# The token stage of an attention and feed-forward kernel in another order

## The edit

VectorE computes the first shift and the second group's variances before it waits for the constants, and the constants are loaded ahead of token groups 2 and 3. Turns and copies of tokens move up in the lists of TensorE, ScalarE and VectorE, key copies and low parts move down. GpSimd does both token roots before the keys, and of each group first the rotation of the keys and then the root of the latents. The queries of unit 0 are rotated by VectorE, in a buffer of their own (`rope_d`). Unit 1 is projected in step 0 and turned in step 3 of the first pair, where it was projected before the first score and turned in step 0.

```diff
--- before.py
+++ after.py
@@ -114,9 +114,14 @@
 
     def sides(p, k):
 
-        return [(what, j) for what, j in side[k]
-                if (p < PAIRS - 1 or what != "absorb" and (what not in ("project", "turn_query") or j < UNITS))
-                and (p > 0 or j >= 0)]
+        found = [(what, j) for what, j in side[k]
+                 if (p < PAIRS - 1 or what != "absorb" and (what not in ("project", "turn_query") or j < UNITS))
+                 and (p > 0 or j >= 0)]
+        if p == 0 and k == 0:
+            found = [("project", 1)]
+        elif p == 0 and k == 3:
+            found = [("turn_query", 1)]
+        return found
 
     def finishes(p, k):
 
@@ -186,6 +191,7 @@
         w_f = wo_T[:, :, :].rearrange("p k (t c) -> p k t c", t=2)
         kT_hi = sb("kT_hi", [P, S], F32R)
         kT_lo = sb("kT_lo", [P, S], F32R)
+        rope_d = sb("rope_d", [P, 4, 2, 2, ROPE // 2], F32)
         prob = sb("prob", [P, PROB_SLOTS, 1024], F32)
         prob16 = sb("prob16", [P, SPLIT_RING * 2 * P], F16)
         v_hi = sb("v_hi", [P, NT, C + 1], F16)
@@ -323,12 +329,12 @@
 
             for part in range(4):
                 load_key_weights(0, part)
-            for g in range(2, 4):
-                sp.dma_start(x_in[:, 4 * g:4 * g + 4], x_v[g]).then_inc(s[f"x_in{g}"], 16)
             sp.dma_start(wscale[:, 0:C], kv_norm_w.partition_broadcast(P)).then_inc(s["const_in"], 16)
             for half_ in range(2):
                 sp.dma_start(wcol[half_ * C:(half_ + 1) * C, :],
                              kv_norm_w.rearrange("(p a) -> p a", a=1)).then_inc(s["const_in"], 16)
+            for g in range(2, 4):
+                sp.dma_start(x_in[:, 4 * g:4 * g + 4], x_v[g]).then_inc(s[f"x_in{g}"], 16)
             sp.dma_start(cos_sb[:, :, :], cos_table.rearrange("(t p) f -> p t f", p=P)).then_inc(s["table_in"], 16)
             sp.dma_start(sin_sb[:, :, :], sin_table.rearrange("(t p) f -> p t f", p=P)).then_inc(s["table_in"], 16)
             sp.wait_ge(s["pad_ok"], 1)
@@ -517,18 +523,10 @@
 
             pool.wait_ge(s["table_in"], 32)
             token_roots(2)
-            latent_roots(0)
-            rope_keys(0, chained)
             token_roots(3)
-            latent_roots(1)
-            rope_keys(1, chained)
-            latent_roots(2)
-            rope_group(0, small_tile(0), 1, chained)
-            pool.wait_ge(s["roped"], 1)
-            rope_keys(2, chained)
-            latent_roots(3)
-            rope_keys(3, chained)
-            rope_group(1, small_tile(1), 2, chained)
+            for g in range(4):
+                rope_keys(g, chained)
+                latent_roots(g)
 
             def split_map(q):
 
@@ -553,6 +551,8 @@
                             scale(r, p * UNITS + j, chained)
                     for what, i in sides(p, k):
                         if what == "project":
+                            if p == 0 and i == 2:
+                                pool.wait_ge(s["roped"], 2)
                             rope_group(i % 2, small_tile(p * UNITS + i), p * UNITS + i + 1, chained)
                         elif what == "absorb":
                             split_w(p + 2)
@@ -768,32 +768,31 @@
             absorb()
 
             turn_x(0)
+            turn_x(1)
             latents(0)
-            turn_x(1)
             turn_latents(0)
             latents(1)
             turn_x(2)
             turn_latents(1)
             turn_keys(0)
             latents(2)
+            turn_x(3)
             pe.wait_ge(s["w_split"], 1)
             project(0)
             turn_latents(2)
             turn_keys(1)
-            turn_x(3)
             latents(3)
             pe.wait_ge(s["roped"], 1)
             turn_query(0)
+            turn_latents(3)
             turn_keys(2)
-            turn_latents(3)
+            pe.wait_ge(s["k_lo_ok"], 3)
             pe.wait_ge(s["q_lo_ok"], 1)
-            project(1)
-            pe.wait_ge(s["k_lo_ok"], 3)
             score(0)
             pe.wait_ge(s["xT_lo_ok"], 4)
             score(1)
 
-            reader = [("qn_ok", 2)]
+            reader = [("q_lo_ok", 1)]
             for p in range(PAIRS):
                 for k in range(STEPS):
                     g = p * STEPS + k
@@ -1090,28 +1089,27 @@
             normalise_tokens(0)
             high_x(0)
             normalise_tokens(1)
+            high_x(1)
             take_turned_latents(0)
-            high_x(1)
+            normalise_tokens(2)
             take_latents(0)
-            normalise_tokens(2)
             take_turned_latents(1)
             high_x(2)
             take_latents(1)
+            normalise_tokens(3)
             high_keys(0)
             high_values(0)
             take_turned_latents(2)
+            high_x(3)
             take_queries(0, 1)
-            normalise_tokens(3)
             take_latents(2)
             high_keys(1)
             high_values(1)
-            high_x(3)
             take_turned_latents(3)
             high_queries(0, 1)
             high_keys(2)
+            take_latents(3)
             high_values(2)
-            take_latents(3)
-            take_queries(1, 2)
             exponentials(0)
 
             def take_side(p, k, what, j):
@@ -1319,20 +1317,20 @@
                               wkva_hi[:, :, :].rearrange("p k c -> p (k c)").bitcast(F32), ALU.subtract)\
                 .then_inc(s["wkva_lo_ok"], 1)
 
+            token_shifts(0)
+            token_variances(1, link)
             dve.wait_ge(s["const_in"], 48)
             dve.wait_ge(s["ones_ok"], 4)
             dve.tensor_scalar(wscale[:, :], wscale[:, :], SCALE, None, ALU.mult).then_inc(s["wscale_ok"], 1)
-            token_shifts(0)
-            token_variances(1, link)
             dve.wait_ge(s["wscale_ok"], 1)
             take_absorbed(1)
             token_shifts(1)
             low_x(0)
             token_variances(2, link)
+            low_x(1)
             token_shifts(2)
-            low_x(1)
+            token_variances(3, link)
             latent_squares(0, link)
-            token_variances(3, link)
             token_shifts(3)
             scale_keys(0)
             low_x(2)
@@ -1340,11 +1338,24 @@
             low_keys(0)
             low_values(0)
             scale_keys(1)
+            low_x(3)
+
+            dve.wait_ge(s["qn_ok"], 1)
+            dve.wait_ge(s["table_in"], 32)
+            two = slice(small_tile(0), NT - small_tile(0), NT - 1 - 2 * small_tile(0))
+            cos = cos_sb[:, two, None, :].to_broadcast([P, 2, 2, ROPE // 2])
+            sin = sin_sb[:, two, None, :].to_broadcast([P, 2, 2, ROPE // 2])
+            even, odd = qn[:, 0, :, :, C:P:2], qn[:, 0, :, :, C + 1:P:2]
+            dve.tensor_tensor(rope_d[:, 0], even, cos, ALU.mult)
+            dve.tensor_tensor(rope_d[:, 1], odd, sin, ALU.mult)
+            dve.tensor_tensor(rope_d[:, 2], even, sin, ALU.mult)
+            link(dve.tensor_tensor(rope_d[:, 3], odd, cos, ALU.mult))
+            dve.tensor_tensor(even, rope_d[:, 0], rope_d[:, 1], ALU.subtract)
+            dve.tensor_tensor(odd, rope_d[:, 2], rope_d[:, 3], ALU.add).then_inc(s["roped"], 1)
+
             latent_squares(2, link)
             low_keys(1)
             low_values(1)
-            scale_keys(2)
-            low_x(3)
 
             def low_queries(slot, n):
                 dve.wait_ge(s["q_hi_ok"], n)
@@ -1378,13 +1389,14 @@
                 dve.reciprocal(inverse[:, r, 0:2], total[:, r]).then_inc(s["inverse_ok"], 1)
 
             low_queries(0, 1)
+            scale_keys(2)
             low_keys(2)
-            low_values(2)
-            latent_squares(3, link)
             dve.wait_ge(s["ident_ok"], 6)
             maxima(0)
+            latent_squares(3, link)
+            low_values(2)
+            maxima(1)
             scale_keys(3)
-            maxima(1)
 
             for p in range(PAIRS):
                 for k in range(STEPS):
```

## What the kernel has to compute

```python
def reference(x, wq, wkv_a, wkv_b, wo, kv_norm_w, ...):
    xn = layernorm(x)                                  # no gain, no bias
    q = (xn @ wq.T).reshape(B, S, 16, 128 + 64)
    q_nope, q_pe = q[..., :128], rope(q[..., 128:])    # pairs rotated by cos, sin
    kv = xn @ wkv_a.T
    kv_lat, k_pe = kv[..., :64], rope(kv[..., 64:])
    q_lat = einsum('bshd,hdc->bshc', q_nope, wkv_b_h[:, :128])
    kv_cache = rmsnorm(kv_lat, kv_norm_w)
    scores = (q_lat @ kv_cache.T + q_pe @ k_pe.T) * SCALE   # causal
    attn = softmax(scores)
    out = (attn @ kv_cache) @ wkv_b_h[:, 128:].T
    x = x + layernorm(out @ wo.T)
    return x + layernorm(ffn(layernorm(x)))            # 704 hidden, int weights
```

## The kernel as it stood

| | before |
|---|---|
| time, median of 3 runs | 1051.47 us (1051.33 to 1053.66) |
| the profiled execution, its time | 1048.37 us |
| its span | 1046.5 us |
| TensorE busy | 976.8 us (93%) |
| VectorE busy | 876.4 us (84%) |
| ScalarE busy | 804.6 us (77%) |
| GpSimd busy | 585.4 us (56%) |

### One profiled run, no edit

One profiled execution on the slowest core, in us unless ns is written; L12 is line 12 of the kernel. 1 busy time (PEld: TensorE's weight loads), 2 busy tenths in 40 slices (PEclk: granted clock), 3 DMA queues, 4 the chain that ended last, 5 costly groups with the idle time before them and its releaser, 6 DMA issues.

```text
span 1046.5 us, 28067 instructions
## 1 busy us (share of the span) xinstructions
PE 976.8 (93%) x10846; PEld 841.7 (80%) x10846; DVE 876.4 (84%) x1647; ACT 804.6 (77%) x1246; POOL 585.4 (56%) x974
## 2 busy tenths in 40 slices
PE   3779999999999999999999999999999977999997
PEld 2579878898889888988988898889888855787775
DVE  4489989998999899989998998999899976656674
ACT  3479889999999889989989999999999954333321
POOL 3546655566556556655565566566556764456522
PEclk9789999999999999999999999999999989999998
DMA  5059989999999999989989998999899972000100
GB/s 124 1 113 218 191 154 187 197 196 178 191 203 180 189 189 200 192 179 204 194 175 184 197 206 170 201 201 176 182 174 203 197 174 72 1 23 19 40 21 20
DMA packets 594193, 159.98 MB, mean 153 GB/s; under 512 B 580880, under 2 KB 593808, under 8 KB 594064
## 3 DMA queue, kind: packets, MB, share of 16 engines
q1 hardware_dynamic: 594064, 158.23, 79.2%
HBM read 13.47 MB, written 2.10 MB: 15 GB/s over the span
## 4 chain that ended last, share of the span: by engine, by line
PE 62%; DVE 23%; POOL 6%; issue 3%; DMA 3%; ACT 2%; SPq 1%; POOLq 0%; DVEq 0%; ACTq 0%
PE scores L734 9%; PE scores L736 8%; PE scores L735 8%; DVE prob L1371 7%; DVE scores L1363 6%; PE latent L760 5%; PE latent L762 4%; PE latent L761 4%; PE shared L641 4%; PE scores L641 3%; PE shared L642 3%; PE shared L643 3%; PE scores L642 2%; PE scores L643 2%; DVE negmax L1366 2%
## 5 line engine op out<-in xcount | busy, mean ns | idle before, releaser
L1371 DVE TENSOR_TENSOR prob<-prob 128x640 f16<-128x640 f32 (+7 forms) x384 | 375.9, 979 | 0.7 <-ACT prob L1002 0.7
L1065 ACT ACTIVATE prob<-scores,negmax 128x640 f32<-128x640 f32 (+7 forms) x384 | 330.7, 861 | 25.2 <-DVE negmax L1366 14.2
L1002 ACT ACTIVATE prob<-prob 128x640 f16<-128x640 f32 (+7 forms) x384 | 310.3, 808 | 26.9 <-DMA probT<-prob 1.5
L734 PE MATMUL scores<-kT_hi,q_hi 128*128 128x512 f32 (+2 forms) x688 | 272.3, 396 | 0.1
L1363 DVE CUSTOM_DVE_ANT_0 scores<-scores,mask 128x640 f32<-128x640 f32 (+7 forms) x256 | 219.6, 858 | 48.0 <-PE scores L736 47.8
L760 PE MATMUL latent<-v_hi,probT 128*128 128x65 f16 x2176 | 243.1, 197 | 5.5 <-ACT raw_out L1002 3.4
L760 PEld LDWEIGHTS latent<-v_hi,probT 128*128 128x128 f16 x2176 | 196.6, 97 | 55.1 <-issue 31.8
L736 PE MATMUL scores<-kT_hi,q_lo 128*128 128x512 f32 (+2 forms) x688 | 240.3, 349 | 0.0
L761 PE MATMUL latent<-v_lo,probT 128*128 128x64 f16 x2176 | 239.6, 192 | 0.0
L735 PE MATMUL scores<-kT_lo,q_hi 128*128 128x512 f32 (+2 forms) x688 | 239.1, 348 | 0.0
L762 PE MATMUL latent<-v_hi,probT 128*128 128x65 f16 x2176 | 238.2, 193 | 0.0
(11 more groups left out here) (193 smaller groups left out, 1813.2 us busy)
## 6 DMA issues: line engine op xcount, KB each, us to landing
probT<-prob SPq DMA_TRANSPOSE x384, 3.7
out_T<-L_attn_x SPq DMA_DIRECT2D x4, 512.0 KB, 5.3
wqn<-L_attn_wq SPq DMA_DIRECT2D x8, 256.0 KB, 3.8
wo_sb<-L_attn_wo SPq DMA_DIRECT2D x16, 128.0 KB, 2.7
x_res<-L_attn_x SPq DMA_DIRECT2D x4, 512.0 KB, 4.0
out<-result SPq DMA_DIRECT2D x8, 256.0 KB, 2.1
wqr<-L_attn_wq SPq DMA_DIRECT2D x16, 64.0 KB, 2.9
w_int<-L_ffn_wq_down SPq DMA_DIRECT2D x2, 352.0 KB, 4.1
```

What stands on the lines that cost most here:

```text
L734: pe.matmul(dst, qh, kh, start=True, stop=False)
L1002: return act.activation(dst, src, ACT.Copy, **kw)
L1065: act.activation(prob[:, g % PROB_SLOTS, 0:w], scores[:, g % SCORE_SLOTS, st["first"]:st["first"] + w], ACT.Exp, bias=negmax[:, r, part:pa ...
L1371: dve.tensor_tensor(split_of(g, 1), prob[:, g % PROB_SLOTS, 0:w], split_of(g, 0), ALU.subtract)\
```

## Expected

TensorE was taken as the limit from the first ten steps of attention on, so early gains shift the rest whole. Gains of 4 + 4 + 2 = 10 us and half a microsecond for keys gave 1041 us, range 1037 to 1045.5.

## On the chip

Run time went down by 0.95%.

| | before | after |
|---|---|---|
| time, median (first timing) | 1052.12 us (4 runs, 1051.33 to 1053.66) | 1042.59 us (4 runs, 1040.76 to 1043.43) |
| ratio, 95% interval | | 0.9905 (0.9887 to 0.9924) |
| time, median (second timing) | 1048.74 us (13 runs, 1046.75 to 1053.71) | 1043.02 us (7 runs, 1040.43 to 1044.86) |
| ratio, 95% interval | | 0.9934 (0.9910 to 0.9957) |
| the profiled execution, its time / span | 1048.37 / 1046.5 us | 1040.76 / 1039.0 us |

The kernel is faster, by 5.7 to 9.5 us as the medians go; the medians of the kernel before lie 3.4 us apart in the two timings. The profiled execution of the kernel before, 1048.37 us, is itself faster than all four of its first timing. The busy times of the engines change by less than 2.5 us each. The gain is idle time at the start: in the first 100 us TensorE is busy for 77.25 us, before the change for 70.59.

The account below looks back on a forecast made before the run.

Parts of the forecast that it names:

- the 10 of the sum: Start of the kernel to the seventh maximum, 69.18 us before: 4 + 4 + 2 = 10 us sooner, at 58 to 60 us.
- Step one: First normalisation, at 13.10 us: VectorE's shift no longer waits 5.01 us behind the small constants, about 4 us sooner.
- Step two: First score, at 52.20 us: VectorE takes unit 0's query rotation off GpSimd, lists reordered; near 44 us, 4 us more.
- Step three: Early scores: unit 1 projected and turned later, its rotation behind scores, removing TensorE's 5.27 us wait; 2 us in the sum.
- The new waits: Score steps: unit 1's queries are needed one step after they are turned, a new wait of 1 to 2 us.
- The half microsecond put down for a shorter backlog of keys: Added to the 10 us at the seventh maximum: half a microsecond for the shorter backlog of keys.
- Step four: Attention from 70 us, TensorE busy 10.00 of 10 us: what is won before shifts the rest of the kernel whole.
- The rival: Early attention: VectorE stalled behind the query's rotation delays keys' low parts, projection and late turn cost over 5.27 us; 1056 us; slower 0.02.

## Review

### Why the prediction was right, and where a step of it was not

The prediction followed the new order with the old durations and gave 1041 us, range 1037 to 1045.5, from a before of 1051.47. Measured were 1042.59 us for 1052.12, and 1043.02 for 1048.74 in a second timing. Direction, range and main mechanism held: the kernel waits less in its first 60 us, and from 100 to 800 us TensorE is busy for 687 of 700 us in both kernels, so that the lead is kept. In two traces of the changed kernel the lead over the trace of the kernel before is 7.69 and 7.34 us at the end of attention, not the 10 of the sum. The time of 1041 us came out closer than this, in the first timing: there the medians differ by 9.5 us, and that part is luck of the executions, as the second timing's 5.7 us shows.

**The main cause** of the gain is that TensorE waits less before attention is in full swing: it reaches the first score at 42.92 us instead of 52.20, and the seventh with two waits of 1.4 us instead of one of 5.27. Three parts were run by themselves. They are told here by the lead at one landmark early in attention, a small subtraction that GpSimd does once for each unit, the second time at 86.84 us before the change and at 79.13 and 79.25 in two traces behind it. The constants alone, loaded sooner and taken out of the way of the first shift, moved it by 4.02 us (4.1 us by the medians, 1047.79 for 1051.90 us). With the first queries' rotation put back on GpSimd the changed kernel had 2.4 to 2.5 us less of its lead there (1045.49 us); GpSimd's root for the keys of group 2 started 2.0 to 2.9 us later. With unit 1 projected before the first score and turned in step 0 again it had 1.1 to 1.2 us less (1044.96 us); 1.3 us more went right behind in one wait for a transfer, of which it is not shown that it belongs to the change. The three add up to 7.6 to 7.8 us, for a lead of 7.6 to 7.7. With one trace of each, and a first score that moves by 2.3 us between four traces of the same code, that they match so closely may be luck. The medians of the last two kernels, 6.4 and 6.9 us under the kernel before in the same timing, do not set them apart from the changed kernel's 5.7 and 9.5. The rest of the reordering, turns and low parts of tokens moved up and roots behind rotations, was not run by itself.

**Step one, 4 us from the constants: right.** The first normalisation went from 13.10 to 8.89 us, and the constants alone gave 4.0 us. Which of its two halves does it, the order of the transfers or that the shift no longer stands behind the wait, was not run apart.

**Step two, that GpSimd's rotation of the first queries holds back the keys of group 2 and the first score, and that its move with the new order gives 4 us more, first score near 44 us: the size was right, to the scatter of that landmark; the wait was only in part the right one.** The first score was at 42.92 and 44.22 us in two traces of the changed kernel, a lead of 9.3 and 8.0 us. But these rows of the kernel before show another wait ahead of it:

```profile
44.19 1.21 DVE L1280 TENSOR_TENSOR xT_lo<-scores,xT_hi 128x1024 fp32r<-128x1024 f32 x1
...
45.46 0.79 PE L641 MATMUL scores<-xT_hi,q_hi 128*128 128x512 f32 x1 [3.57 <-DVE xT_lo L1280]
...
48.69 0.46 POOL L444 TENSOR_TENSOR out_T<-rope_t 128x128 f32<-128x128 f32 x1
49.25 1.08 PE L692 MATMUL scores<-ident,out_T 128*128 128x128 f32 x4
```

TensorE waited 3.57 us for the low parts of the last tokens, which stood in VectorE's list behind the scaled keys of group 2, and had nearly no idle time from there to the first score at 52.20. It reached the turn of these keys at 49.25 us, 0.1 us behind the end of their rotation on GpSimd. So both paths ended together, and moving the rotation alone would have won little, as I read these rows; the new order, which has those low parts at 34.33 us, went with it. This was not run. That the rotation binds in the new order is shown by putting it back (the first score came at 46.03 us).

**Step three, 2 us more from the move of unit 1, maximum of the seventh score at 58 to 60 us: right in size at that landmark, but in another place, and not all of it lasted.** The maximum came at 59.36 and 60.91 us, the second outside the forecast. With the move undone it came at 62.79, 1.9 to 3.4 us later; at GpSimd's second subtraction 1.1 to 1.2 us of that were left. And most of it was in the lead at the first score already: put back in front of it, the projection ran at half clock and took 2.73 us where it takes 1.43 among the score steps, at full clock. The slow clock then falls on the first scores in its place. Behind the first score the lead grew by 0.5 and 0.3 us only. The new waits were forecast at 1 to 2 us and measured 1.36 and 1.41. The half microsecond put down for a shorter backlog of keys was not looked for in any run.

**Step four, that what is won ahead of 70 us shifts the rest whole: here the sum went wrong.** The lead was 9.82 us at the seventh maximum and 7.71 us at GpSimd's second subtraction; in a second trace 8.27 and 7.59. The sum had no term for TensorE's clock. TensorE was busy without a break from 60 to 70 us, as forecast, but for part of it at half its clock: after the two short waits its granted clock was 0.50 (1.2 GHz) from about 57 us to a little past 63, and a product of 384 columns took 0.52 us. Before the change the slow stretch lay at about 57 to 64 us, half of it in the wait of 5.27 us, and ended ahead of the seventh maximum at 69.18:

```profile
60.00:62.00 2.00, 1.44 (x6) 1.47 (x7) 0.00 (x0) 0.32 (x1) 0.41 (x1) 0.50 0.68 172
62.00:64.00 2.00, 2.00 (x10) 2.00 (x10) 1.41 (x2) 1.80 (x3) 0.00 (x0) 0.50 0.00 0
64.00:66.00 2.00, 2.00 (x13) 1.75 (x13) 2.00 (x4) 1.84 (x4) 0.00 (x0) 0.97 0.02 4
```

Now it reaches behind the seventh maximum, on full steps. With products added that fill the two waits the clock stayed at 1.00, the same product took 0.34 us, and the stretch from the seventh maximum to the second subtraction took 17.90 us in each of two traces, for 19.77 and 18.34 unfilled and 17.66 before. The longer the slow clock lasted behind that maximum, the longer the stretch: about 4 us of it with 19.77, 2 with 18.85 (the kernel with the first queries back on GpSimd), 1 with 18.34. In the second trace, then, this step cost only 0.7 us, and most of what is missing from the 10 us was missing at the first score already; up to there and a little beyond, the clock was 0.50 from about 27.7 to 34.5 us and from 41.4 to 48.2, where in the first trace it was so from 29.3 to 32.7 and from 43 to 46.4. That this costs the 1.3 us between the two first scores is likely and was not tested. Filling the waits did not shorten the whole time either (1043.56 and 1042.80 us). The Trainium skill, "TensorE: Matmul & The Clock Gate", section "What's actually happening", says that the slow clock is the default and that activity releases it; the traces agree, with 0.50 behind the waits and 1.00 again some microseconds of work later.

**The rival** that was named, VectorE held up by the rotation so that keys come late, to 1056 us, did not come: VectorE ended the six operations at 37.8 us, and they took 2.4 us, no longer than GpSimd's 2.9. VectorE had no idle time in front of them.

**The time and the trace.** The gain by the medians is 9.5 us in one timing and 5.7 in another, by the traces 7.5 us of span. The scatter is that of executions: the stretch behind attention, the same code in all, took from 193.0 to 196.5 us in eight traces. In the changed kernel's two, four microseconds of it ran at a clock of 1.00 and of 0.58.

### What to carry to other kernels

An engine's busy share says nothing on its clock. When a change moves a wait, ask what runs right behind it: a wait of TensorE can cost itself and then some microseconds at half speed, and here that was cheaper where the slow stretch ran into a further wait than where it ran into full steps. It does not follow each wait (one of 1.31 us, behind and ahead of dense work, left the clock at 1.00). A projection took 1.43 us at full clock and 2.73 at half, but moving it away from behind a wait wins that difference only if nothing else has to run in the slow stretch; here the first scores did. And where a landmark inside the trace differs from the median by a few microseconds, take a second trace before explaining the rest.

### What the runs showed of the hardware

- Two waits of only 1.36 and 1.41 us, with 0.63 us of work between them, were followed by a granted clock of 0.50 from about 57 us to a little past 63. In a second trace the same two waits, 1.35 and 1.41 us, were followed by it for half as long, from 58.4 to 61.8 us (estimates from the mean clock of stretches of 1 us). One wait of 1.86 us for a transfer was followed by it in another execution, from just before 179 to 182 us; one of 1.31 us, 76.7 to 78.0 us in the kernel with unit 1 projected before the first score again, was not.
- The slow clock does not come at the same place in each execution. Four traces of code that is the same to there reached the first score between 41.93 and 44.22 us.
- The same operation on VectorE, 128x128 with two inputs in memory, took 0.28 us just ahead of GpSimd's rotation of keys, and 0.56 us a little later, when both were at it. GpSimd's took 0.63 and then 0.50 to 0.52 us at that time and 0.46 us with VectorE not rotating. These are rows of the changed kernel:

```profile
35.47 0.28 DVE L1349 TENSOR_TENSOR rope_d<-qn,cos_sb 128x128 f32<-128x128 f32 x1
...
35.66 0.63 POOL L445 TENSOR_TENSOR rope_t<-out_T,cos_sb 128x128 f32<-128x128 f32 x1 [4.34 <-ACT out_T L1001]
35.67 0.29 DVE L1350 TENSOR_TENSOR rope_d<-qn,sin_sb 128x128 f32<-128x128 f32 x1
35.87 0.56 DVE L1351 TENSOR_TENSOR rope_d<-qn,sin_sb 128x128 f32<-128x128 f32 x1
```

  The Trainium skill, "GPSIMD Engine Reference", section "Key points", says that GpSimd shares its SBUF interfaces with VectorE, and contends with its instructions of two SBUF inputs; the 0.56 us and GpSimd's 0.63 agree. VectorE's second operation, which began 0.01 us behind GpSimd's first, still took 0.29 us, and no run has VectorE rotate with GpSimd idle, so the share of contention is not isolated. The rotation took 2.4 us on VectorE, where six times 0.28 would be 1.7, an estimate.
